# An eight-layer kernel: the ALiBi attention computed by pairs of heads, with its products placed in row and column groups of TensorE

## The diff under test

The unit is now a pair of heads, 128 units in all. The scores of the two heads are two matmuls whose operands lie in neighbouring groups of 32 rows and whose results go to two different banks. The queries and keys get two more rows each, with positions and slopes, so that their product holds the bias as if keys lay on one side of the queries; what is wrong inside the diagonal 128x128 block is put right by bf16 matmuls of 128 columns with the matrix `beyond`. The values of four heads are four matmuls, each with 32 stationary columns, into four groups of 32 partitions of one bank; the output projection is then four accumulating matmuls per tile in place of one. VectorE makes the row sums with a reduction of its own, GpSimd divides the probabilities before the transposes, and ScalarE copies the transposed probabilities out of PSUM. TensorE's program is unrolled; the other engines loop over 16 pairs. One bank, number 7, serves the projections, the transposes of the input and the output projection. The zeroed value buffer has 2,048 columns per partition where it had 8,704; the tables `offsets` and `beyond` are loaded where `apart` was.

```diff
+    PAIRS = 8
+    UNITS = SEQS * PAIRS
+    ROOT_SCALE = float(HD) ** -0.25
...
-        wq, wk, wv = sb("a2_wq", [D, G, P]), sb("a2_wk", [D, G, P]), sb("a2_wv", [D, D])
-        wo, bo, bv = sb("a2_wo", [D, D]), sb("a2_bo", [P, D]), sb("a2_bv", [P, D])
-        bq, bk = sb("a2_bq", [P, G]), sb("a2_bk", [P, G])
-        apart_f = sb("a2_apart_f", [P, TPS, LEN])
+        wqk, wv = sb("a2_wqk", [D, G, 2, P]), sb("a2_wv", [D, D])
+        wo, bo, bv = sb("a2_wo", [P, G, D]), sb("a2_bo", [P, D]), sb("a2_bv", [P, D])
+        bqk = sb("a2_bqk", [P, G, 2])
+        offsets = sb("a2_offsets", [P, G, 2, LEN])
+        beyond_f = sb("a2_beyond_f", [P, TPS, P])
...
-        v = sb("a2_v", [P, 2, TPS, HEADS * (D + HD)])
-        v_blocks = v[:].rearrange("p s t (h c) -> p s t h c", h=HEADS)
-        neg_top, total, inv = sb("a2_neg_top", [P, 2, TPS]), sb("a2_total", [P, 2, TPS, HEADS]), sb("a2_inv", [P, TPS, HEADS])
-        prob, probT = sb("a2_prob", [P, 2, TPS, LEN]), sb("a2_probT", [P, 2, 2 * LEN])
-        inv_wide = sb("a2_inv_wide", [P, TPS, D])
-        att_raw, attT = sb("a2_att_raw", [D, LEN]), sb("a2_attT", [D, LEN])
-        (staged, turned, xT_ready, projected, qkv_ready, scored, topped, expd, flipped, probT_ready, summed,
-         inverted, att_kept, inv_spread, inv_turned, attT_ready, out_made, based, added) = (
+        stage, xT = sb("a2_stage", [P, TPS, D]), sb("a2_xT", [D, 2, LEN])
+        qk = sb("a2_qk", [P, 2, 2, LEN])
+        v = sb("a2_v", [P, 2, TPS, HEADS, R])
+        neg_top, total, inv = (sb("a2_" + n, [P, 2, 2, TPS]) for n in ("neg_top", "total", "inv"))
+        prob, prob_n, probT = sb("a2_prob", [P, 4, 2, TPS, LEN]), sb("a2_prob_n", [P, 2, 2, TPS, LEN]), sb("a2_probT", [P, 4, 2, TPS, LEN])
+        attT = sb("a2_attT", [P, 2, G, LEN])
...
+        beyond = sb("a2_beyond", [P, TPS, P], BF16)
...
-                nc.vector.tensor_copy(apart[:], apart_f[:])
+                nc.vector.tensor_copy(beyond[:], beyond_f[:])
+                for g in range(G):
+                    nc.vector.scalar_tensor_tensor(offsets[:, g], bqk[:, g, :, None].to_broadcast([P, 2, LEN]), ROOT_SCALE,
+                                                   offsets[:, g], ALU.mult, ALU.add)
                 for n in range(len(SLOPE_PARTS)):
-                    nc.vector.tensor_scalar(diag[:, n, :], core.ident[:], slopes[:, n:n + 1], None, ALU.mult)
-        TURN_INV, OUTPUT, FRONT, PROJECT = 3, 5, 7, 8
-        PARTS = G + 1
-        def over_sequences(eng, turn):
-            turn(-1, 1, before=False, now=False, following=True)
-            turn(0, 0, before=False, now=True, following=True)
-            with eng.Fori(0, (SEQS - 2) // 2) as i:
-                for n in range(2):
-                    turn(2 * i + 1 + n, 1 - n, before=True, now=True, following=True)
-            turn(SEQS - 1, 1, before=True, now=True, following=False)
-            turn(SEQS, 0, before=True, now=False, following=False)
+                    nc.vector.tensor_scalar(diag[:, n, :], core.ident[:], slopes[:, n:n + 1], 2.0, ALU.mult, ALU.mult)
...
+        def over_pairs(eng, step):
+            for k in range(FIRST, 16):
+                step(0, k, lambda lag, k=k: 0 <= k - lag, lambda lag, ring, k=k: k - lag >= ring,
+                     lambda off, k=k: 0 <= k // 8 + off)
+            with eng.Fori(0, (UNITS - 32) // 16) as i:
+                for k in range(16):
+                    step(i * 2 + 2, k, lambda lag: True, lambda lag, ring: True, lambda off: True)
+            for k in range(16 + LAST + 1):
+                step(SEQS - 2, k, lambda lag, k=k: k - lag < 16, lambda lag, ring: True, lambda off, k=k: k // 8 + off < 2)
+        def in_line(eng, step):
+            for k in range(FIRST, UNITS + LAST + 1):
+                step(0, k, lambda lag, k=k: 0 <= k - lag < UNITS, lambda lag, ring, k=k: k - lag >= ring,
+                     lambda off, k=k: 0 <= k // 8 + off < SEQS)
...
+            @block.tensor
+            def _(pe):
+                def step(b0, k, has, reused, seq):
+                    s = k % 8
+                    if s % 2 == 0 and has(-2):
+                        u, g = pair(b0, k, -2), (k + 2) % 8 // 2
+                        slot = (k + 2) // 8 % 2
+                        if g == 0:
+                            pe.wait_ge(v_ready, sequence(b0, k, 1) + 1)
+                            if seq(-1):
+                                pe.wait_ge(added, sequence(b0, k, -1) + 1)
+                        if reused(-2, 2):
+                            pe.wait_ge(qk_ready, b0 * G + (k + 2) // 2)
+                        if s == 2 and seq(1):
+                            pe.wait_ge(xT_ready, sequence(b0, k, 1) + 1)
+                        if s == 4 and seq(1):
+                            pe.wait_ge(v_ready, sequence(b0, k, 1) + 1)
+                        for n in range(2):
+                            mm = pe.matmul(bank[7][:, n * LEN:(n + 1) * LEN], wqk[:, g, n, :], xT[:, slot, :], start=True, stop=True)
+                        mm.then_inc(qk_made, 1)
+                    if has(0):
+                        u, a, g, e = pair(b0, k, 0), k % 2, s // 2, s % 2
+                        if e == 0:
+                            pe.wait_ge(qk_ready, b0 * G + (k // 2 + 1))
+                        if reused(0, 2):
+                            pe.wait_ge(expd, u - 1)
+                        for t in range(TPS):
+                            for h in range(2):
+                                rows = slice((2 * e + h) * R, (2 * e + h + 1) * R)
+                                pe.matmul(bank[2 * a + h][:, t * LEN:(t + 1) * LEN], qk[rows, g % 2, 0, t * P:(t + 1) * P],
+                                          qk[rows, g % 2, 1, :], start=True, stop=False)
+                            for h in range(2):
+                                head = 4 * g + 2 * e + h
+                                out = bank[2 * a + h][:, t * LEN + t * P:t * LEN + (t + 1) * P]
+                                for n in range(first_part[head], first_part[head + 1]):
+                                    mm = pe.matmul(out, beyond[:, t, :], diag[:, n, :], start=False, stop=n == first_part[head + 1] - 1)
+                        mm.then_inc(scored, 1)
+                    if has(3):
+                        u, a = pair(b0, k, 3), (k - 3) % 2
+                        pe.wait_ge(prob_ready, u + 1)
+                        if reused(3, 1):
+                            pe.wait_ge(probT_ready, u)
+                        for h in range(2):
+                            for j in range(TPS):
+                                for t in range(TPS):
+                                    mm = pe.transpose(bank[4 + h][:, j * LEN + t * P:j * LEN + (t + 1) * P],
+                                                      prob_n[:, a, h, t, j * P:(j + 1) * P], core.ident[:])
+                        mm.then_inc(flipped, 1)
+                    if has(4) and k % 2 == 1:
+                        u, g, slot = pair(b0, k, 4), (k - 4) % 8 // 2, (k - 4) // 8 % 2
+                        pe.wait_ge(probT_ready, u + 1)
+                        if reused(4, 2):
+                            pe.wait_ge(attT_ready, b0 * G + (k - 4) // 2)
+                        for j in range(TPS):
+                            for c in range(G):
+                                mm = pe.matmul(bank[6][c * R:(c + 1) * R, 0:LEN], v[:, slot, j, G * g + c, :],
+                                               probT[:, (k - 5 + c // 2) % 4, c % 2, j, :], start=j == 0, stop=j == TPS - 1)
+                        mm.then_inc(attended, 1)
+                    if s == 1 and seq(1):
+                        b = sequence(b0, k, 1)
+                        pe.wait_ge(staged, TPS * b + TPS)
+                        if has(-1):
+                            pe.wait_ge(qk_ready, b0 * G + ((k + 1) // 2 + 1))
+                        for t in range(TPS):
+                            mm = pe.transpose(bank[7][:, t * P:(t + 1) * P], stage[:, t, :], core.ident[:])
+                        mm.then_inc(turned, 1)
+                    if s == 3 and seq(1):
+                        b, slot = sequence(b0, k, 1), (k // 8 + 1) % 2
+                        pe.wait_ge(xT_ready, b + 1)
+                        if has(-1):
+                            pe.wait_ge(qk_ready, b0 * G + ((k + 1) // 2 + 1))
+                        for t in range(TPS):
+                            mm = pe.matmul(bank[7][:, t * D:(t + 1) * D], xT[:, slot, t * P:(t + 1) * P], wv[:], start=True, stop=True)
+                        mm.then_inc(v_made, 1)
+                    if s == 5 and seq(-1):
+                        b, slot = sequence(b0, k, -1), (k // 8 - 1) % 2
+                        pe.wait_ge(attT_ready, G * b + G)
+                        if has(-1):
+                            pe.wait_ge(qk_ready, b0 * G + ((k + 1) // 2 + 1))
+                        for t in range(TPS):
+                            for g in range(G):
```

(176 more changed lines are left out.)

80 lines of the change are left out of this document (removed).

## What the kernel has to compute

```python
x = x + _L2_attn_ref(_layernorm(x, axis=-1), Wqkv, bqkv, Wout, bout)

def _L2_attn_ref(x, Wqkv, bqkv, Wout, bout):
    n_heads = 16
    B, L, D = x.shape                     # 16, 256, 128
    head_dim = D // n_heads               # 8
    qkv = (x @ Wqkv + bqkv).reshape(B, L, 3, n_heads, head_dim)
    q, k, v = (qkv[:, :, 0], qkv[:, :, 1], qkv[:, :, 2])
    scores = jnp.einsum('bqhd,bkhd->bhqk', q, k) / math.sqrt(head_dim)
    pos = jnp.arange(L)
    bias = -jnp.abs(pos[None, :] - pos[:, None]).astype(jnp.float32)
    slopes = jnp.asarray(_alibi_slopes(n_heads))      # 2 ** (-h / 2)
    scores = scores + slopes[None, :, None, None] * bias[None, None]
    probs = jax.nn.softmax(scores, axis=-1)
    out = jnp.einsum('bhqk,bkhd->bqhd', probs, v).reshape(B, L, D)
    return out @ Wout + bout
```

## Baseline

| | before |
|---|---|
| time, median of 3 | 6694.26 us (6692.56 to 6694.56) |
| profiled execution | 6696.02 us, span of the core 6694.4 us |
| granted TensorE clock, mean | 0.938 of full speed |
| TensorE busy | 6007.0 us (90%) |
| TensorE weight loads | 4862.0 us (73%) |
| VectorE busy | 4462.4 us (67%) |
| ScalarE busy | 3301.9 us (49%) |
| GpSimd busy | 2340.7 us (35%) |

### One profiled run, no edit

The page is one execution under the profiler, slowest core; times in us unless marked ns, Lnnn a source line. Parts: engine busy times, 40 slices in busy tenths (PEclk is TensorE's granted clock), DMA queues, the critical chain, the costliest instruction groups (busy, mean ns, idle before and its releaser), DMA issues. The chain is left out here.

```text
span 6694.4 us, 216974 instructions
## 1 busy us (share of the span) xinstructions
PE 6007.0 (90%) x81576; PEld 4862.0 (73%) x81576; DVE 4462.4 (67%) x11064; ACT 3301.9 (49%) x9681; POOL 2340.7 (35%) x2453
## 2 busy tenths in 40 slices
PE   5855599999699999989998999999899977998988
PEld 2243466666488778877887887788788866888988
DVE  6557544444588778868886887788688854333333
ACT  2623222222366556646664665566466633444444
POOL 0000100000277557736773775577377710000000
PEclk9975799999899999999999999999999987988989
DMA  0000000000122212212221222122122200000000
GB/s 14 1 8 3 7 1 0 0 0 0 44 66 65 63 47 64 66 42 66 67 65 44 66 65 63 47 64 65 42 67 66 65 22 15 14 0 14 0 14 13
DMA packets 258464, 240.14 MB, mean 36 GB/s; under 512 B 57680, under 2 KB 251744, under 8 KB 254960
## 3 DMA queue, kind: packets, MB, share of 16 engines
q1 hardware_dynamic: 257776, 229.85, 12.9%
HBM read 38.81 MB, written 2.10 MB: 6 GB/s over the span
## 5 line engine op out<-in xcount | busy, mean ns | idle before, releaser
L1642 POOL TENSOR_TENSOR w_rope<-w_by_cos,w_by_sin 128x512 f32<-128x512 f32 x768 | 976.4, 1271 | 70.3 <-DVE w_by_sin L1574 70.3
L1636 POOL TENSOR_TENSOR w_unit<-w_rope,w_inv_norm 128x512 f32<-128x512 f32 x768 | 800.8, 1043 | 277.6 <-issue 228.7
L1470 PE MATMUL banks<-w_w,w_xT 128*128 128x256 f32 x3072 | 799.3, 383 | 14.1 <-DVE w_by_sin L1574 14.1
L1688 ACT COPY w_v<-banks 128x256 f32<-128x256 f32 x768 | 285.8, 372 | 973.0 <-PE banks L1549 973.0
L1573 DVE TENSOR_TENSOR w_by_cos<-banks,w_cos 128x512 f32<-128x512 f32 x768 | 531.0, 691 | 273.3 <-ACT w_square L1659 267.3
L1626 POOL TENSOR_TENSOR w_prob_n<-w_prob,w_inv_total 128x256 f32<-128x256 f32 x768 | 480.3, 625 | 532.5 <-DVE w_inv_total L1609 524.8
L2164 ACT ACTIVATE m_hid<-banks,m_bias 128x256 f32<-128x256 f32 x1024 | 429.1, 470 | 383.2 <-PE banks L2131 376.7
L1470 PEld LDWEIGHTS banks<-w_w,w_xT 128*128 128x128 f32 x3072 | 528.1, 192 | 60.2 <-DVE w_by_sin L1574 19.6
L1249 ACT ACTIVATE a_prob<-banks,a_neg_top 128x256 f32<-128x256 f32 x512 | 237.8, 469 | 652.5 <-DVE a_neg_top L1107 652.5
L1549 PE MATMUL banks<-w_w,w_xT 128*128 128x128 f32 x3072 | 549.8, 302 | 7.8 <-ACT w_xT L1650 5.0
L2194 DVE SCALAR_TENSOR_TENSOR x<-banks,m_comb,x 128x128 f32 (+1 forms) x512 | 156.0, 346 | 586.1 <-PE banks L2141 586.1
(11 more groups left out here) (436 smaller groups left out, 12272.5 us busy)
## 6 DMA issues: line engine op xcount, KB each, us to landing
w_v_win<-w_v SPq DMA_DIRECT2D x2688, 64.0 KB, 2.0
w_v_win<-w_v SPq DMA_DIRECT2D x384, 32.0 KB, 1.9
w_w<-in_r_w SPq DMA_DIRECT2D x7, 1536.0 KB, 6.4
m_w<-in_m_w SPq DMA_DIRECT2D x8, 1024.0 KB, 5.8
w_wo<-in_r_wo SPq DMA_DIRECT2D x7, 1024.0 KB, 8.1
g_w<-in_g_w SPq DMA_DIRECT2D x6, 384.0 KB, 3.1
out_x<-x SPq DMA_DIRECT2D x1, 2048.0 KB, 8.7
g_w<-in_g_w SPq DMA_DIRECT2D x6, 192.0 KB, 2.9
```

The source lines that it names most:

```text
L1470: mm = pe.matmul(bank[a][:, t * 2 * P:(t + 1) * 2 * P], xT[:, slot, t * P:(t + 1) * P], w[:, hp, 0:2 * P], start=True, stop=True)
L1636: nc.gpsimd.tensor_tensor(unit[:, a].rearrange("p (g f) -> p g f", f=HD2), rope[:, a].rearrange("p (g f) -> p g f", f=HD2), inv_norm[:, a, ...
L1642: nc.gpsimd.tensor_tensor(rope[:, a], by_cos[:, a], by_sin[:, a], ALU.add).then_inc(roped, 1)
```

## Measured

The edit saved 5.1% of the run time.

The changed kernel takes 6353.06 us (median of 4 runs, 6349.71 to 6356.66) against 6693.41 us (median of 4 runs): a ratio of 0.9492, 95% interval 0.9476 to 0.9509, or 340 us less. The profiled execution took 6356.03 us, its span 6354.2 us.

What follows compares the result with a forecast made beforehand. TensorE was taken to bound the stage at 7.1 us per pair. Terms -1.24 - 1.45 - 0.2 + 0.5 = -2.4 us, about -2.1 after partial overlap, times 128: -270 us, giving 6422 us, range 6350 to 6510 us.

Steps and rivals of the forecast that it cites:

- TensorE bounds the stage: Main loop: TensorE is busy for all 909 us, 7.1 us per pair, so only what changes on TensorE counts.
- The values: Values on TensorE: four column groups side by side cut a pair's 1.94 us to 0.49, -1.45 us per pair.
- The scores: Score products on TensorE: two row groups side by side cut a pair's 2.48 us to 1.24, -1.24 us.
- The deduction for partial overlap: TensorE: if two passes of each f32 matmul let neighbours overlap only in part, some 0.5 us per pair is lost.
- The bias term: Bias matmuls on TensorE: half the columns, about -0.2 us per pair.
- The costs added: TensorE, per pair: fourfold output projection and hand-overs of bank 7, together +0.5 us in the sum.
- The output projection: TensorE: the output projection becomes fourfold, about +0.15 us per pair.
- TensorE's waits for bank 7: Hand-overs of bank 7: estimated at four per sequence of 0.6 to 0.8 us, +0.35 us per pair.
- The strongest way to the other side: No overlap in either group kind: 6.9 us per pair, 7.4 with further hand-overs, kernel 6730 us; chance of slower 0.03.
- The other engines fit: Other engines stay below 4.7 us per pair: VectorE about 3.3, ScalarE 3.2, GpSimd about 2 us.

## Looking back

### Why the prediction was right in direction, and 69 us short

The prediction was 6422 us, from 6350 to 6510 us; the kernel took 6353.06 us, 3 us inside the lower end of that range. Its mechanism held; a deduction that it made for partial overlap was wrong, and its term for the bias was far too small. Errors of the other sign, in the costs above all, cancelled part of this.

The times per kind of work below come from TensorE's timeline, cut at each start: a line of the kernel is given the time from its start to the start of the next line, waits included, summed over the main loop.

**TensorE bounds the stage: right.** The kernel before kept TensorE busy for all 909 us of this stage's main loop. After the change it is busy for 540 of 569 us, the next engine for 384. Time added on TensorE comes back in full. Sending the values of four heads to one column group lengthened TensorE's timeline by 2.57 us, 64 times (164 us), and the kernel by 161 us; reading the scores of both heads from one row group lengthened it by 0.42 us, 256 times (108 us), and the kernel by 110 us.

**Main cause: matmuls in different row and column groups run side by side.** With the values of four heads sent to one column group, all else as in the changed kernel, it took 6514 us; with both heads' scores read from one row group 6463 us; with both 6631 us, against 6353 us. So the overlap is worth 278 of the 340 us. On TensorE's timeline, eight value matmuls with 256 columns take 1.00 us in four column groups and 3.57 us in one. The Trainium skill, in "TensorEngine Tiling (Array Packing)", section "Key Properties", states that tiles operate independently and can execute their loads and matmuls in parallel. The traces of this case agree, at 3.6 times for four column groups. The other 62 us are what the smaller bias, fewer changes of tile shape and narrower value matmuls give, less the work and the waits that were added.

**The values, forecast to save 1.45 us per pair by overlap: right in size.** The timeline gives 181.5 us over 128 pairs, 1.42 us. Overlap alone gave 161 us. The other 20 us fit the narrower matmuls: in one column group they take 0.89 us per head (3.57 us for four), where the wide ones took 0.97. No run isolates that part.

**The scores, forecast to save 1.24 us per pair by overlap: right in size, of two causes.** The timeline gives 153.9 us, 1.20 us per pair. The forecast halved the whole 0.62 us from one product's start to the next instruction, in which only about 0.43 us are columns: two products of the kernel before, put in a row, take 1.06 us. The rest goes with the change between tiles of 32 rows and tiles of 128 rows. The overlap alone gave 110 us; the other 44 us fit making that change half as often, which took about 48 us out of the scores' time when it was done in the kernel before.

**The deduction for partial overlap was wrong.** The prediction feared that the two records of each f32 matmul would let neighbours overlap only in part. It named 0.5 us per pair and took 0.3 us off its sum, 38 us in all. Nothing of that is seen. Two products in neighbouring row groups need 0.64 us where one alone needed 0.62; sixteen value records take 1.00 us, and four records alone 0.97.

**The bias term was mis-sized: 0.2 us per pair forecast, 0.69 measured.** The forecast gave 26 us for all pairs, the timeline 88.6 us. In the kernel before, cutting every bias matmul to half its columns alone saved 53 us. That is twice the forecast, and it is arithmetic that the forecast did only roughly: 1,024 matmuls, 128 columns less each, 0.052 us. The other 36 us fit the changes of tile shape. Regrouping the kernel before, so that each head changes tile shape half as often, saved 73.5 us, about 26 of them in the bias's time. The remaining 10 us are hardly a gain: a change that stood behind a bias matmul now stands behind the transposes of the probabilities. In one pair of the changed kernel the same four bias records take 0.32 us where scores follow and 0.23 us where transposes follow, and eight transposes ahead of another shape take 0.97 us where two times four took 0.87.

**The costs added: 0.5 us per pair forecast, 0.69 measured.** Of the two costs that had a term, one was too small and the other too large. The output projection with four accumulating matmuls per tile costs 33.5 us by the timeline, of which 9.4 are a wait behind it: 0.19 us per pair where 0.15 was forecast. TensorE's waits for bank 7 were forecast at four per sequence, 0.35 us per pair (45 us). They are three per sequence and 28 us, 0.22 us per pair, as TensorE's waits show (who waited for whom, us in total, times, longest):

```profile
PE banks L1118 <- DVE a_v L1226: 9.7, 15, 0.7
PE banks L1118 <- issue: 9.4, 14, 0.7
PE banks L1118 <- ACT a_xT L1293: 8.8, 15, 0.6
```

The "issue" line is the wait for the residual addition: in the timeline the next projection starts 0.1 us behind the end of VectorE's write of `x`:

```profile
1100.07 0.42 DVE L1234 TENSOR_TENSOR x<-x,banks 128x256 f32 x1 [2.76 <-PE banks L1182]
...
1100.59 1.10 PE L1118 MATMUL banks<-a_xT,a_wqk 128*128 128x256 f32 x4 [0.69 <-issue]
```

The two together are 0.41 us, below the forecast. What made the costs larger than forecast had no term at all: the transposes of the probabilities (+17 us), the projections of queries and keys (+14.5 us) and some 5 us in the rest, 0.28 us per pair. Changes of tile shape and the half clock at the loop's start are in them; no run separates them.

**The clock had no term.** The prediction read the main loop at full clock and left it so. In the changed kernel the granted clock is 0.50 for the first 24 us of the loop and 1.00 behind. As an estimate from the records per us in both stretches, that costs 12 us.

**The sum.** Per pair, measured: -1.20 - 1.42 - 0.69 + 0.69 = -2.62 us, times 128 = -336 us, against the kernel's 340. The forecast was -1.24 - 1.45 - 0.2 + 0.5 = -2.4 us, and -2.1 us with the 0.3 us for partial overlap; 128 times that leads from 6694 to 6425 us, and it wrote 6422. With the 0.5 us that it named it would have come to 6451 us, left at -2.4 us to 6387 us.

**The strongest way to the other side, no overlap at all, would not have been a loss.** The prediction put the loop without overlap at 6.9 us per pair, which leaves out the 0.5 us of costs that its own sum has, and with 0.5 us of further waits between engines at 7.4 us and 6730 us. The changed kernel without both overlaps took 6631 us, 65 us below the kernel before, and 6.6 us per pair. The smaller bias and fewer changes of tile shape outweigh the added work.

**The other engines fit: right.** VectorE was forecast at 3.3 us per pair, ScalarE at 3.2, GpSimd at about 2. Over the loop they are busy for 384, 349 and 251 us, that is 3.0, 2.7 and 2.0 us per pair, under the loop's 4.45 us.

### What to carry to other kernels

Where a stage is bound by TensorE and its matmuls use a quarter of the rows or columns, place neighbouring ones in different groups and issue them next to each other. Two row groups and four column groups were measured here; for these, price the group at the time of one, and check the price by sending all to one group. Count the changes of tile shape on TensorE's timeline as a cost of their own, about 0.3 us for a pair of changes here, and order the work so that all products of one shape come together; with the scores of both row tiles ahead of both biases the changed kernel took 6312 us, another 41 us less. When a number of matmuls is fixed, price their columns one by one (matmuls times columns saved) and not by a round figure.

### What the runs showed of the hardware that was not expected

- The change between 32-row and 128-row tiles and back costs about 0.3 us. Saving one such pair of changes per head in the kernel before gave 0.29 us each (73.5 us over 256 heads), and saving one per pair of heads in the changed kernel 0.32 us each (41 us over 128), whether one product runs in the 32-row shape or two side by side. The Trainium skill, in "TensorEngine Tiling (Array Packing)", section "Key Properties", states: "Changing tiling mode (not just tile) drains the TensorE". The traces agree as to the cost: a weight load of the bias carries an idle time of 0.33 us ("issue") each time it follows a score product at full clock, as here in the changed kernel:

```profile
1106.02 0.23 PEld L1135 LDWEIGHTS banks<-a_diag,a_beyond 128*128 128x128 bf16 x4 [0.33 <-issue]
```

- The two records of an f32 matmul do not hold up the neighbour in the next group: 16 records of 256 columns in four column groups take 1.00 us, and the same 16 in one column group 3.57 us.
- TensorE's clock rose later in the changed kernel. In both kernels it was at half clock (0.50, that is 1.2 GHz) when TensorE began this stage behind 36 to 37 us of idle time. In the kernel before, the projections followed each other from 812.6 us on without a gap, and the clock was at full speed (2.4 GHz) from 818 us. In the changed one TensorE waited 0.46, 0.52 and 0.78 us ahead of its first three groups of projections, and the clock rose at 847 us of the span, 24 us into the main loop. No run shows whether these waits are the reason.
